# The routed sum gated on GpSimd and added by TensorE, and the check of the bound moved, in a layer with a state-space mixer and routed experts

## What was changed

- The sum of pairs 0 to 3 is multiplied by the gb row on GpSimd, and two matmuls against the identity add it in `ps_acc` behind the shared block's down product. `add_routed` on VectorE is gone.
- The down weights of pairs 4 and 5 are now multiplied by gb as well, five pairs in place of three, so all of VectorE's sum is scaled. This GpSimd work waits for `combs`.
- `raw` of pair 3 is behind the combining weights in place of ahead of them. `check_decays` is behind `raw` of pair 5 in place of ahead of it.
- In front of the gate products, the zero matmuls are 4 in place of 5, and stand behind the matmul that spreads gb.

```diff
-                    if t == 0 and q >= WEIGHED + PLAIN:
-                        pe.wait_ge(down_scaled, q - WEIGHED - PLAIN + 1)
+                    if t == 0 and q >= WEIGHED:
+                        pe.wait_ge(down_scaled, q - WEIGHED + 1)
...
                     for i in range(2):
                         for s in range(SUB):
-                            last = mm(tokens_of(ps_acc, s), tokens_of(act_o[:, PAIRS - 1], i * SUB + s), w_down[:, unit(PAIRS - 1) + i],
-                                      start=False, stop=i == 1 and s == SUB - 1)
+                            mm(tokens_of(ps_acc, s), tokens_of(act_o[:, PAIRS - 1], i * SUB + s), w_down[:, unit(PAIRS - 1) + i],
+                               start=False, stop=False)
+                    pe.wait_ge(routed_ready, (t + 1) * ROUTED_STEPS)
+                    for s in range(SUB):
+                        last = mm(tokens_of(ps_acc, s), ident[:], tokens_of(routed[:], s), start=False, stop=s == SUB - 1)
                     last.then_inc(down_ps, 1)
...
+                    mm(ps_gb_row, gb_bounded.broadcast_to([P, P]), ident[:])
                     if t == 0:
                         zeros(bank[0], WARM[4])
-                    mm(ps_gb_row, gb_bounded.broadcast_to([P, P]), ident[:])
...
                     if t == 0:
+                        pool.wait_ge(mid_dve.sem, mid_dve.done("combine"))
                         pool.wait_ge(mid_act.sem, mid_act.done("gb_row"))
                         pool.wait_ge(w_big[2], 16)
-                        for q in range(WEIGHED + PLAIN, PAIRS):
+                        for q in range(WEIGHED, PAIRS):
...
-                    G.tensor_add(routed[:], weighed[:, 0, 0:SUB * DM], weighed[:, 0, SUB * DM:]).then_inc(routed_ready, 1)
+                    G.tensor_add(weighed[:, 1, 0:SUB * DM], weighed[:, 0, 0:SUB * DM], weighed[:, 0, SUB * DM:]).then_inc(routed_ready, 1)
+                    pool.wait_ge(routed_ready, t * ROUTED_STEPS + WEIGHED)
+                    G.tensor_mul(routed[:].rearrange("p (s d) -> p s d", d=DM), weighed[:, 1, 0:SUB * DM].rearrange("p (s d) -> p s d", d=DM),
+                                 gb_row[:].unsqueeze(1).broadcast_to([P, SUB, DM])).then_inc(routed_ready, 1)
...
-                def add_routed(t):
-                    dve.wait_ge(routed_ready, (t + 1) * WEIGHED)
-                    dve.wait_ge(summed, t * LAST_STEPS + 2 * SUB * PLAIN)
-                    V.tensor_add(so_far[:], so_far[:], routed[:]).then_inc(all_summed, 1)
-                    dve.wait_ge(all_summed, 2 * t + 1)
-                    V.tensor_mul(out_sb[:], so_far[:].rearrange("p (s d) -> p s d", d=DM), gb_row[:].unsqueeze(1).broadcast_to([P, SUB, DM])).then_inc(
-                        all_summed, 1)
...
-                    raw(t, 3)
                     route_selected(steps)
                     route_weights(t, steps)
+                    raw(t, 3)
                     raw(t, 4)
                     if t == 0:
                         check_own(check)
+                    raw(t, 5)
+                    if t == 0:
                         check_decays(check)
-                    raw(t, 5)
...
-                    add_routed(t)
                     weigh(t, WEIGHED + 2)
                     weigh(t, WEIGHED + 3)
                     finish(t)
...
-WARM = [6, 3, 2, 4, 5]
+WARM = [6, 3, 2, 4, 4]
```

More of the change, by code:

```diff
@@ L60 @@
 LAST_STEPS = 2 * SUB * (PAIRS - 1 - WEIGHED) + 1
-PLAIN = 2
+ROUTED_STEPS = WEIGHED + 1
 FRONT_PE = ["xc_far", "xc_near", "var_far", "mod", "var_near", "taps", "pre_w", "in_far", "conv_far", "in_near", "gates",
@@ L254, in build_program @@
         down_ps, weighed_ready, routed_ready = sem("down_ps"), sem("weighed_ready"), sem("routed_ready")
-        summed, all_summed = sem("summed"), sem("all_summed")
+        summed = sem("summed")
         down_scaled = sem("down_scaled")
@@ L560, in shared_down @@
                     if t == 0:
-                        pe.wait_ge(down_scaled, PAIRS - WEIGHED - PLAIN)
+                        pe.wait_ge(down_scaled, PAIRS - WEIGHED)
                     for i in range(2):
                         for s in range(SUB):
-                            last = mm(tokens_of(ps_acc, s), tokens_of(act_o[:, PAIRS - 1], i * SUB + s), w_down[:, unit(PAIRS - 1) + i],
-                                      start=False, stop=i == 1 and s == SUB - 1)
+                            mm(tokens_of(ps_acc, s), tokens_of(act_o[:, PAIRS - 1], i * SUB + s), w_down[:, unit(PAIRS - 1) + i],
[3 more added lines that the diff above has]
+                        last = mm(tokens_of(ps_acc, s), ident[:], tokens_of(routed[:], s), start=False, stop=s == SUB - 1)
                     last.then_inc(down_ps, 1)
@@ L778, in weigh @@
                         if t == 1:
-                            act.wait_ge(routed_ready, WEIGHED)
+                            act.wait_ge(routed_ready, ROUTED_STEPS)
                     for i in range(2):
@@ L932, in tail @@
                         if q >= 2:
-                            pool.wait_ge(routed_ready, t * WEIGHED + q - 1)
+                            pool.wait_ge(routed_ready, t * ROUTED_STEPS + q - 1)
                         G.tensor_add(weighed[:, 0], weighed[:, 0], weighed[:, q]).then_inc(routed_ready, 1)
-                    pool.wait_ge(routed_ready, t * WEIGHED + WEIGHED - 1)
-                    G.tensor_add(routed[:], weighed[:, 0, 0:SUB * DM], weighed[:, 0, SUB * DM:]).then_inc(routed_ready, 1)
+                    pool.wait_ge(routed_ready, t * ROUTED_STEPS + WEIGHED - 1)
+                    G.tensor_add(weighed[:, 1, 0:SUB * DM], weighed[:, 0, 0:SUB * DM], weighed[:, 0, SUB * DM:]).then_inc(routed_ready, 1)
+                    pool.wait_ge(routed_ready, t * ROUTED_STEPS + WEIGHED)
+                    G.tensor_mul(routed[:].rearrange("p (s d) -> p s d", d=DM), weighed[:, 1, 0:SUB * DM].rearrange("p (s d) -> p s d", d=DM),
+                                 gb_row[:].unsqueeze(1).broadcast_to([P, SUB, DM])).then_inc(routed_ready, 1)
                 def run(r):
@@ L1287, in weigh @@
                             at = (2 * (q - WEIGHED) + i) * SUB + s
-                            if q == WEIGHED + PLAIN and i == 0 and s == 0:
-                                dve.wait_ge(all_summed, 2 * (t + 1))
                             if at >= SUB:
@@ L1292, in weigh @@
                             cols, e = slice((i * SUB + s) * DM, (i * SUB + s + 1) * DM), 2 * q + i
-                            part = so_far[:, s * DM:(s + 1) * DM] if q < WEIGHED + PLAIN else out_sb[:, s]
+                            part = so_far[:, s * DM:(s + 1) * DM]
                             if at < SUB:
@@ L1310, in finish @@
                     dve.wait_ge(summed, (t + 1) * LAST_STEPS - 1)
-                    V.tensor_add(out_sb[:].rearrange("p s d -> p (s d)"), out_sb[:].rearrange("p s d -> p (s d)"), ps_acc).then_inc(summed, 1)
+                    V.tensor_add(out_sb[:].rearrange("p s d -> p (s d)"), so_far[:], ps_acc).then_inc(summed, 1)
                 def tail(t, check):
```

## The computation

```python
x = x + ga * mamba(h)                       # first half of the layer
h = layernorm(x) * (1 + cb) + sb            # 256 tokens of 128 channels on each core
# 16 experts, each 128 -> 128 -> 128, and one shared block as wide as two experts
combine = weights of the 4 chosen experts of each token, 0 for the others
y = down(silu(gate(h)) * up(h))             # for each expert
routed = einsum('etd,te->td', y, combine)
sh = silu(h @ sh_gate) * (h @ sh_up) @ sh_down
x = x + gb * (routed + sh)                  # gb: one row of 128 channels
```

## The kernel as it stood

| | us |
|---|---|
| time, median of 3 | 69.77 (69.61 to 69.79) |
| the profiled execution's own time | 69.67 |
| its span on the slowest core | 68.0 |
| spans of the 8 cores | 66.8 to 68.0 |
| TensorE busy | 62.2 (91%) |
| VectorE busy | 46.9 (69%) |
| ScalarE busy | 37.4 (55%) |
| GpSimd busy | 29.5 (43%) |

### Profiler output for the unedited kernel

The page is one execution under the profiler, slowest core; times in us unless marked ns, Lnnn a source line. Parts: engine busy times, 40 slices in busy tenths (PEclk is TensorE's granted clock), DMA queues, the critical chain, the costliest instruction groups (busy, mean ns, idle before and its releaser), DMA issues.

```text
span 68.0 us, 1396 instructions; the slowest of 8 cores (66.8 to 68.0 us)
## 1 busy us (share of the span) xinstructions
PE 62.2 (91%) x370; PEld 50.8 (75%) x370; DVE 46.9 (69%) x134; ACT 37.4 (55%) x78; POOL 29.5 (43%) x43
## 2 busy tenths in 40 slices
PE   2999999999999999999999999999999997999700
PEld 0337686888677767789856859999999996999600
DVE  0001059888137999899998846588799879987950
ACT  0521489573997796789962455963120499830000
POOL 3400000000075787004938999999960007792000
PEclk9999999999999999999999999999999999999999
DMA  0594389999999200000000000000000000000002
GB/s 0 85 262 121 84 175 247 299 314 293 309 331 352 96 5 0 0 0 0 0 0 0 5 0 0 0 10 0 0 0 5 0 0 0 10 0 0 14 5 82
DMA packets 1947, 5.28 MB, mean 78 GB/s; under 512 B 336, under 2 KB 1104, under 8 KB 1552
## 3 DMA queue, kind: packets, MB, share of 16 engines
q1 hardware_dynamic: 1504, 4.89, 24.5%
q10 hardware_dynamic: 432, 0.26, 1.4%
HBM read 5.02 MB, written 0.13 MB: 76 GB/s over the span
## 4 chain that ended last, share of the span: by engine, by line
PE 59%; DVE 15%; issue 13%; ACT 5%; POOL 3%; DVEq 1%; POOLq 0%; ACTq 0%
PE bank L342 59%; ACT weighed L783 2%; POOL weighed L934 2%; DVE out_sb L1297 2%; DVE pair L1255 2%; DVE work L1280 2%; ACT work L806 2%; POOL routed L936 1%; DVE seg L1005 1%; DVE so_far L1303 1%; DVE out_sb L1305 1%; DVE out_sb L1311 1%; ACT sq L789 1%; DVEq L1157 0%; DVE decayed L1015 0%
## 5 line engine op out<-in xcount | busy, mean ns | idle before, releaser
L342 PE MATMUL bank<-warm 128*128 128x512 bf16 x32 | 10.2, 457 | 1.3 <-DVE warm L1075 1.3
L342 PE MATMUL bank<-w_down,work 128*128 128x128 f32 x72 | 9.3, 276 | 0.0
L342 PEld LDWEIGHTS bank<-w_down,work 128*128 128x128 f32 x72 | 8.6, 192 | 0.0
L342 PEld LDWEIGHTS bank<-warm 128*128 128x128 bf16 x32 | 3.5, 115 | 5.7 <-issue 3.8
L806 ACT ACTIVATE work<-bank 128x512 f32<-128x512 f32 x9 | 5.5, 619 | 4.1 <-PE bank L342 4.0
L902 POOL TENSOR_SCALAR A_neg<-A_pos 128x32 f32<-128x32 f32 x1 | 0.3, 294 | 16.5 <-ACT A_pos L746 16.5
L783 ACT ACTIVATE weighed<-bank,combs 128x128 f32<-128x128 f32 x16 | 4.8, 430 | 4.0 <-DVE combs L1274 4.0
L934 POOL TENSOR_TENSOR weighed<-weighed 128x512 f32<-128x512 f32 x3 | 3.8, 1282 | 6.6 <-ACT weighed L783 6.6
L920 POOL TENSOR_TENSOR w_gate_lo<-w_gate,w_gate_hi 128x384 fp32r<-128x384 f32 x6 | 6.1, 1010 | 1.5 <-DVE t_one L1142 1.5
L920 POOL TENSOR_TENSOR w_up_lo<-w_up,w_up_hi 128x384 fp32r<-128x384 f32 x6 | 6.7, 1113 | 0.0
L1280 DVE TENSOR_TENSOR work<-work,bank 128x512 f32<-128x512 f32 x9 | 6.1, 682 | 0.8 <-ACT work L806 0.4
(11 more groups left out here) (203 smaller groups left out, 154.4 us busy)
## 6 DMA issues: line engine op xcount, KB each, us to landing
w_gate<-w_gate_in SPq DMA_DIRECT2D x1, 1152.0 KB, 8.9
w_up<-w_up_in SPq DMA_DIRECT2D x1, 1152.0 KB, 11.9
w_down<-w_down_in SPq DMA_DIRECT2D x1, 1152.0 KB, 14.7
lates<-lates_in SPq DMA_DIRECT2D x1, 272.0 KB, 4.8
setup<-setup_in SPq DMA_DIRECT2D x1, 263.0 KB, 4.2
w_mod<-w_mod_in SPq DMA_DIRECT2D x1, 256.0 KB, 4.1
projs<-projs_in SPq DMA_DIRECT2D x1, 144.0 KB, 2.2
x_sb<-x ACTq DMA_DIRECT2D x1, 128.0 KB, 3.8
```

The costliest lines, as they stand in the source:

```text
L342: return nc.tensor.matmul(out, lhsT, rhs, start=start, stop=stop)
```

## Timing with the edit

New time over old: 1.020, so slower.

| | before | after |
|---|---|---|
| time, median, us | 69.72 (69.61 to 69.79) | 71.01 (70.83 to 71.64) |
| ratio, 95% interval | | 1.020 (1.015 to 1.026) |
| profiled execution's time, us | 69.67 | 71.64 |
| spans of the cores, us | 66.8 to 68.0, mean 67.45 | 68.0 to 70.1, mean 68.84 |
| start of the final add, mean of the cores, us | 64.70 | 65.64 |

The kernel is slower by 1.3 us, where 0.6 us less was forecast. Times are medians of all executions; ratios use the fast ones alone, without those in which one die ran longer at a lower clock or the time lay over 1.5% above the fastest of the same kernel. `h_hi` is the high part of the norm's output, on ScalarE, with which the second half begins; it starts up to 1.2 us apart on the eight cores, and counted from it the final add lies at the same place on all of them to 0.05 us.

A forecast was written before the change was run, and what follows sets the result against it. With add_routed gone, TensorE's path was to bound the end: 64.23 + 0.35 - 0.65 + 0.5 = 64.4 us. The final add would start near 64.6 instead of 65.27, gaining 0.7: 69.1 us, range 68.7 to 69.7.

The forecast's parts named there:

- the move of GpSimd's work behind `combs`: Ranks step on VectorE: no longer beside GpSimd's scaling, it falls from 1.23 us towards 0.685, giving back 0.54.
- the late raw of pair 3: TensorE at pair 3: raw ends about 53.1, wanted at 52.6, so the down product starts some 0.35 us later.
- Without `add_routed` VectorE's last weightings end about a microsecond earlier, and TensorE releases the final add: Kernel's end: last weightings follow down products of pairs 6 and 7; final add starts near 64.6, not 65.27, gaining 0.7.
- its danger: Ranks step stays 1.23, five GpSimd scalings slow raws 3 to 5, TensorE waits: 70.1 us; slower was given 0.09.
- The shorter warm-up: Ahead of combs: it should give 0.2 us, helping bring combs to 52.4 to 52.6 in place of 53.34.
- TensorE's wait for the up product of pair 7: TensorE at pair 7: the wait for raw of pair 5 is removed, about 0.6 us; the sum subtracts 0.65.
- the two matmuls against the identity: TensorE's end: two added matmuls, priced by the two for x, cost about 0.5 us net.
- GpSimd's routed product: Near the kernel's end, on GpSimd: ready over a microsecond before TensorE wants it.

The follow-up runs named there:

- the new ending alone: Kernel before, with routed sum gated on GpSimd and added by TensorE, no add_routed, five scalings without a wait for combs; old order and warm-up: 69.21 us, ratio 0.994.

## Review

### Why the prediction was wrong

The main cause is that GpSimd's scaling of the down weights and its sums now run beside `check_decays`, nine small steps on VectorE. Those of them that read two SBUF tiles, or scale two columns from SBUF to SBUF, wait until the GpSimd instruction that is running has ended. The check took 4.58 us in place of 1.64 and everything behind it on VectorE came later: raw of pair 6 started at 59.92 in place of 57.2, TensorE waited 0.67 us for it, and the final add started at 66.09 in place of 65.27. With GpSimd kept idle beside the check, and all else in the new order, the check took 1.63 us, and the kernel took 69.59 us in place of 71.01; that is the time of before (ratio 0.9996). The scalings are left out in that kernel, and TensorE shows no wait for them in the changed one. With raw of pair 3 put back ahead of the combining weights, and the check left as long as the change made it, the final add didn't come earlier even on the two cores that kept full clock (26.24 us behind the start of the second half, `h_hi`, in place of 26.20).

The step of the prediction that failed is the move of GpSimd's work behind `combs`. It was counted as a gain of 0.54 us and as nothing at its new place; there it made the check 2.9 us longer. A second step was sized wrong: the late raw of pair 3 put TensorE's down product off by 1.03 us in place of 0.35. So the kernel with the short check is only as fast as before, and not at the 69.1 us that were forecast: counted from `h_hi`, its final add starts 0.20 us earlier than before, where 0.7 was forecast.

The prediction, point by point:

- **Without `add_routed` VectorE's last weightings end about a microsecond earlier, and TensorE releases the final add.** Sound as a mechanism: with the new ending alone put into the kernel before, the last weightings start 0.84 us earlier, they and the final add wait for TensorE, and the kernel took 69.21 us, 0.6% less than before (0.3 to 0.8%). In the changed kernel it did not come about, since VectorE was late by the check.
- **Moved behind `combs`, the scaling gives the ranks step its 0.54 us back.** Right: 0.69 in place of 1.23. What it does at its new place is the step that failed: the sum took the check at its old length. I saw that GpSimd blocks a VectorE step with two SBUF operands, moved GpSimd's work by 5 us, and didn't look at what it would now stand beside. The prediction named five scalings beside the raws of pairs 3 to 5 as its danger; the raws kept 0.68 to 0.69 us there (each reads one operand from PSUM), and the check was the victim.
- **The down product of pair 3 starts 0.35 us later, as raw of pair 3 is behind `combs`.** It started at 53.69 in place of 52.76; with the 0.10 us that the second half lay earlier, 1.03 us later. The sum had missed the hole of 0.47 us that opens between `sel` and its reduction when raw of pair 3 no longer runs just ahead of them, and it counted on 0.2 us from the warm-up. With GpSimd away from the check, raw of pair 3 ahead again brought the down product to 52.78, and the final add forward by 0.86 us; with the check long it brought nothing.
- **The shorter warm-up gives 0.2.** It gave nothing: the first gate product started 0.25 us behind the end of `h` on its high part in both kernels (40.65 behind 40.40, 40.75 behind 40.50), so that operand held it, not the zero matmuls.
- **Raw of pair 5 ahead of the check removes TensorE's wait for the up product of pair 7; the two matmuls against the identity cost 0.5.** Right in both. The up product started 0.91 us behind the product ahead of it before (56.61 to 57.52), 0.24 after (57.46 to 57.70), so 0.67 went; the sum took 0.65, though its sentence says 0.6. From the start of the shared block's down product to TensorE's end it is 1.50 us in place of 1.06, so the matmuls cost 0.44. With the check put back ahead of raw of pair 5 TensorE waited 1.58 us there and the kernel took 71.18 us. But the wait moved to the up product of pair 8 (0.67 us), behind the longer check.
- **GpSimd's routed product is ready over a microsecond before TensorE wants it.** Right: it ended at 62.81, and TensorE came to it at 65.08.

The size also has a part in the store. The final add is later by 0.94 us on the mean of the cores, the mean span by 1.39. The rest, 0.45 us, lies behind the final add: the store landed in 1.9 to 3.2 us after the change, in 1.8 to 2.1 before. With GpSimd idle beside the check and raw of pair 3 ahead, the store took 2.6 to 3.0 us in place of 2.0 to 2.2 and ate most of the 0.86 us that the engines had won (69.55 us, against 69.59 with raw of pair 3 behind `combs`). What lengthens it was not tried. In that kernel a fetch of 16 KB of instructions overlapped the store's packets on all eight cores, and with raw of pair 3 behind `combs` it lay almost wholly ahead of them; but on the cores of the changed kernel with the longest stores it lay ahead as well. Two fetches of 8 KB started beside the store's packets on six cores of the changed kernel, but two of these six had short stores (1.9 us). So a collision with a fetch is argued at most, and the reason stays open.

The Trainium skill has the rule, in "SBUF — State Buffer", section "Who interferes with whom": a VectorE instruction with two SBUF inputs, or one in a mode that uses both ports, shares its second port pair with a GpSimd instruction that reads SBUF, one side holds it for a whole instruction and the other stands still; one with a single SBUF input outside that mode, or a reduction, doesn't. This case's traces agree: the products of two SBUF tiles waited (1.22 us for two columns), and so did two-column scalings from SBUF to SBUF (0.67 and 1.06 us). A reduction of 512 columns beside the scalings did not (0.68 us, as before), nor did one of 32 columns beside one of GpSimd's sums, in the kernel whose scalings don't wait for `combs` (0.18 us), nor the raws with one operand in PSUM (0.69 us). In the kernel whose scalings don't wait for `combs` a scaling of one column beside the sum took 0.15 us, so not every scaling waits.

### What to carry to other kernels

When work of GpSimd is moved away from a VectorE step that it blocked, list the VectorE steps at the new place by where their operands lie. A two-column step that is blocked costs as much as a large one there, up to nearly a whole GpSimd instruction (0.5 to 1.1 us more for each row here, of sums of 1.28 us and scalings of 0.70), so a chain of small SBUF steps is the worst neighbour. And a gain that shows at the last compute instruction has to be followed to the landing of the store before it is counted.

### What the runs showed of the hardware that was not expected

- With scalings issued back to back on GpSimd, VectorE gets its turn at the end of one of them nearly always, but not always. With the new ending alone the ranks step took 1.21 to 1.25 us on seven cores and 2.61 on the eighth; there it ended 0.54 us behind the last of the five scalings. With raw of pair 3 ahead in the changed kernel, three products of the check took 2.12 us on core 2, in place of 0.87, and the check 5.99. Core 4 of the kernel with the new ending alone:

```profile
47.76 3.50 POOL L931 TENSOR_TENSOR w_down<-w_down,gb_row 128x256 f32<-128x256 f32 x5
49.19 2.61 DVE L1261 TENSOR_TENSOR pair<-pair,lates 128x512 f32<-128x512 f32 x1
```

- TensorE's clock fell behind a wait of 1.81 us on some cores and not on others. With raw of pair 3 ahead in the changed kernel, core 2 waited 3.21 us and had a granted clock of 0.50 from 62 to 68 us, the lower level of 1.2 GHz; five cores waited 1.81 to 1.83 us, and 16 passes of their down products took 3.04 to 3.40 us in place of 2.05; cores 6 and 7 waited the same 1.81 us and stayed at 1.000. In the other four executions it was in part other cores that stayed near full clock. Why the cores differ stays open.
- `sel` and its reduction, two dependent small steps of VectorE, stand 0.28 to 0.29 us apart, start to start, when raw of pair 3 runs just ahead of them, on all cores of the four kernels with that order (51.38 to 51.66 on core 2 with raw of pair 3 ahead in the changed kernel). They stand 0.66 to 0.67 apart when it doesn't (51.18 to 51.84), and 0.90 to 0.92 where `sel` itself also waited for GpSimd. The reason was not tried.
